# The expert stage's token rows transposed by DMA instead of by TensorE

**Trace summary.** The page is one execution under the profiler, slowest core; times in us unless marked ns, Lnnn a source line. Parts: engine busy times, 40 slices in busy tenths (PEclk is TensorE's granted clock), DMA queues, the critical chain, the costliest instruction groups (busy, mean ns, idle before and its releaser), DMA issues. The chain is left out here.

```text
span 2260.3 us, 41614 instructions
## 1 busy us (share of the span) xinstructions
PE 1830.4 (81%) x12055; PEld 1254.3 (55%) x12055; DVE 1364.6 (60%) x2853; ACT 1129.9 (50%) x1955; POOL 808.4 (36%) x1109
## 2 busy tenths in 40 slices
PE   2878789898998998999899897205999999999900
PEld 1434355555555555555555554204999999999900
DVE  5666777777777877877777774244333333333356
ACT  2245456555655655655555555034555555555523
POOL 5010111314323422332331333522444444444458
PEclk9789899999989989989989999557999999999955
DMA  5454545455355444444534531146222222222177
GB/s 183 81 148 118 125 91 131 88 115 122 86 114 103 104 99 99 127 76 99 139 77 111 117 80 31 36 159 210 65 65 68 66 64 65 65 68 66 59 231 261
DMA packets 158225, 237.91 MB, mean 105 GB/s; under 512 B 42384, under 2 KB 87312, under 8 KB 157840
## 3 DMA queue, kind: packets, MB, share of 16 engines
q1 hardware_dynamic: 109472, 127.36, 26.0%
q0 software_dynamic: 31600, 87.85, 12.6%
q10 hardware_dynamic: 17024, 20.97, 2.8%
HBM read 147.37 MB, written 88.74 MB: 104 GB/s over the span
## 5 line engine op out<-in xcount | busy, mean ns | idle before, releaser
L757 ACT ACTIVATE a_probs<-stp 128x512 f32<-128x512 f32 x1024 | 576.2, 597 | 584.2 <-PE stp L666 580.1
L936 DVE TENSOR_REDUCE a_mx<-sm 128x1 f32<-128x512 f32 x1024 | 686.0, 684 | 287.5 <-PE sm L659 283.1
L659 PE MATMUL sm<-k_st,q_st 96*128 96x512 f32 x1024 | 485.8, 477 | 107.4 <-DMA k_st<-qk_d 77.4
L659 PEld LDWEIGHTS sm<-k_st,q_st 96*128 96x128 f32 x1024 | 205.0, 200 | 424.7 <-issue 180.6
L666 PE MATMUL stp<-q_st,k_st 98*128 98x512 f32 x1024 | 425.6, 417 | 4.9 <-DMA q_st<-mt_d 3.4
L638 PE MATMUL cacc<-a_probs,v_aug 128*32 128x512 f32 x2048 | 298.7, 657 | 43.2 <-ACT a_ctx_t L700 41.9
L1340 DVE SCALAR_TENSOR_TENSOR e_h<-ps_u,u_scale,e_sg 128x512 f32<-128x512 f32 x144 | 108.1, 751 | 329.9 <-PE ps_u L1251 329.9
L1213 POOL DMA_INDIRECT pair_d<-e_yw,e_pair x144 | 141.9, 985 | 285.3 <-ACT e_yw L1316 259.9
L666 PEld LDWEIGHTS stp<-q_st,k_st 98*128 98x128 f32 x1024 | 205.5, 201 | 38.6 <-ACT a_probs L757 11.1
L451 POOL TENSOR_SCALAR a_rs<-a_st 128x4 f32<-128x4 f32 x48 | 10.9, 227 | 523.2 <-DVE a_st L774 523.2
L1205 POOL DMA_INDIRECT e_xg<-xn_d,e_pair x144 | 139.4, 968 | 95.9 <-DMA e_pair<-table_d 52.4
(11 more groups left out here) (218 smaller groups left out, 3145.9 us busy)
## 6 DMA issues: line engine op xcount, KB each, us to landing
q_st<-qk_d SPq DMA_DIRECT2D x192, 128.0 KB, 3.9
k_st<-qk_d SPq DMA_DIRECT2D x192, 128.0 KB, 5.5
qk_d<-a_qk_hi SPq DMA_DIRECT2D x64, 256.0 KB, 2.3
qk_d<-a_qk_lo SPq DMA_DIRECT2D x64, 256.0 KB, 2.7
f_acc<-pair_d SPq DMA_DIRECT2D x32, 512.0 KB, 6.3
y_d<-a_y POOLq DMA_DIRECT2D x16, 512.0 KB, 4.4
a_xp<-in_L_attn_hidden_states POOLq DMA_DIRECT2D x16, 512.0 KB, 5.6
a_yp<-y_d POOLq DMA_DIRECT2D x16, 512.0 KB, 6.3
```

The costliest lines, as they stand in the source:

```text
L659: te.matmul(sm[r % 2][:], q_st[0:KR, ga, j, r * P:(r + 1) * P], k_st[0:KR, ga, j, :], start=True, stop=True).then_inc(sm_full, 1)
L757: sc.activation(probs[:, j % 2, r, :], stp[r % 2][:], ACT.Exp, scale=HD ** -0.5).then_inc(exp_done, 1)
L936: ve.reduce_max(mx[:, ga % 2, 4 * j + r:4 * j + r + 1], sm[r % 2][:], AX_X).then_inc(max_done[r % 2], 1)
```

**Timings so far.**

| | us |
|---|---|
| median of 3 runs | 2273.55 |
| lowest, highest | 2270.01, 2285.2 |
| the profiled execution | 2262.08 |
| its span | 2260.3 |

**Reference program.**

```python
# L0_attn_hidden_states: (16, 512, 256) f32, 8192 tokens of width 256; 8 experts of hidden width 512, top 2
x = x + _layernorm(_attn_block(_layernorm(x), gamma, beta, W_qkv, b_qkv, W_out, b_out))
x = x + _layernorm(_L0_ffn_ref(_layernorm(x), router, gating, up, down))

def _L0_ffn_ref(x, router_kernel_DE, kernel_gating_EDF, kernel_up_EDF, kernel_down_EFD):
    probs_BSE = jax.nn.softmax(jnp.einsum('BSD,DE->BSE', x, router_kernel_DE))
    weights_BSK, indices_BSK = jax.lax.top_k(probs_BSE, 2)
    full_weights_BSE = ...                       # softmax of the two weights, on the chosen experts
    act_BSEF = jax.nn.silu(jnp.einsum('BSD,EDF->BSEF', x, kernel_gating_EDF))
    fuse_BSEF = act_BSEF * jnp.einsum('BSD,EDF->BSEF', x, kernel_up_EDF)
    down_BSED = jnp.einsum('BSEF,EFD->BSED', fuse_BSEF, kernel_down_EFD)
    return jnp.einsum('BSED,BSE->BSD', down_BSED, full_weights_BSE)
```

**Modification.** The transposes on TensorE, the copy on ScalarE, the identity in f16 and the PSUM tiles `ps_x` go. SyncE issues two `dma_start_transpose` a tile from the gathered rows `xg` to `x_t`, which has four buffers in place of two; TensorE waits for those transfers. A gather waits for the transposing transfers of the tile that used its buffer. SyncE loads the token lists five tiles ahead, in the same stream of instructions as the transfers.

```diff
--- before.py
+++ after.py
@@ -971,6 +971,8 @@
 U = 8
 RB = 4
 SUB = 2
+XT = 4
+PAIRS_AHEAD = 5
 TE = SUB * P
 DUMP = 2048
@@ -1140,22 +1142,20 @@
         pair = sb("pair", [P, U, SUB, 4], I32)
         xg = sb("xg", [P, 4, SUB, 512], F16)
-        x_t = sb("x_t", [P, 2, 4 * N], F16)
+        x_t = sb("x_t", [P, XT, 4 * N], F16)
         sg = sb("sg", [P, 2, 2 * N])
         h = sb("h", [P, 2, 2, 2 * N])
         h_t = sb("h_t", [P, 2, 2, 4 * N], F16)
         yw = sb("yw", [P, 4, SUB, 256])
-        ident16 = sb("ident16", [P, P], F16)
-        ps_x = [ctx.enter_context(nc.psum_tensor(f"ps_x{i}", [P, 4 * N], F16)) for i in range(2)]
         ps_g = [ctx.enter_context(nc.psum_tensor(f"ps_g{i}", [P, 2 * N], F32)) for i in range(2)]
         ps_u = [ctx.enter_context(nc.psum_tensor(f"ps_u{i}", [P, 2 * N], F32)) for i in range(2)]
         ps_y = [ctx.enter_context(nc.psum_tensor(f"ps_y{i}", [P, SUB, 256], F32)) for i in range(2)]
         pair_in = [sem(f"pair_in{k}") for k in range(U)]
         x_in, stored = [sem(f"x_in{k}") for k in range(4)], [sem(f"stored{k}") for k in range(4)]
-        xt_full, xt_free = sem("xt_full"), sem("xt_free")
+        xt_in = [sem(f"xt_in{k}") for k in range(XT)]
         g_full, u_full, sg_done, h_done = sem("g_full"), sem("u_full"), sem("sg_done"), sem("h_done")
-        passed, ident_done = sem("passed"), sem("ident_done")
+        passed = sem("passed")
         h_hi, h_lo = sem("h_hi"), sem("h_lo")
         y_full, yw_done = sem("y_full"), sem("yw_done")
@@ -1181,17 +1181,31 @@
         with nc.Block() as block:
             @block.sync
             def _(sp):
-                def body(i, k, o):
+                def pairs(i, k, o):
                     off = sp.value_load(R["tile_off"][0:1, bass.ds(i, 1)], min_val=0, max_val=E * RT - TE)
                     wait(sp, stored[k % 4], 16 * SUB * (2 * o + k // 4 - 1))
                     sp.dma_start(pair[:, k], table_d[bass.ds(off, TE), :].rearrange("(s p) c -> p s c", p=P)).then_inc(pair_in[k], 16)
+                def x_turn(i, k, o):
+
+                    sp.wait_ge(x_in[k % 4], 16 * SUB * (o * (U // 4) + k // 4 + 1))
+                    wait(sp, u_full, 2 * (i - XT + 1))
+                    for s in range(SUB):
+                        turned = x_t[:, k % XT, :].rearrange("p (c n) -> p c n", c=4)[:, :, s * P:(s + 1) * P]
+                        sp.dma_start_transpose(turned, xg[:, k % 4, s, :]).then_inc(xt_in[k % XT], 16)
+
                 def rows_ahead():
                     for n in range(ahead(T)):
                         sp.dma_start(R["x2_ahead"][:, n], x2_d[n * 512:(n + 1) * 512, :].rearrange("(t p) h -> p t h", p=P)).then_inc(R["x2_ahead_in"], 16)
+                def body(i, k, o):
+                    if there(i, PAIRS_AHEAD):
+                        pairs(i + PAIRS_AHEAD, (k + PAIRS_AHEAD) % U, o + (k + PAIRS_AHEAD) // U)
+                    x_turn(i, k, o)
+                for k in range(PAIRS_AHEAD):
+                    pairs(k, k, 0)
                 steps(sp, body, rows_ahead)
             @block.gpsimd
@@ -1199,7 +1213,8 @@
                 def gather(i, k, o):
                     pool.wait_ge(pair_in[k], 16 * (o + 1))
-                    wait(pool, xt_full, i - 3)
+                    if there(i, -4):
+                        pool.wait_ge(xt_in[k % XT], 16 * SUB * (2 * o + k // 4))
                     for s in range(SUB):
                         carry(pool, passed)
                         pool.indirect_dma_start(xg[:, k % 4, s, :], None, xn2_d,
@@ -1227,14 +1242,6 @@
             def _(pe):
                 te = nc.tensor
-                def x_turn(i, k, o):
-                    pe.wait_ge(x_in[k % 4], 16 * SUB * (o * (U // 4) + k // 4 + 1))
-                    wait(pe, xt_free, i - 1)
-                    for s in range(SUB):
-                        for c in range(4):
-                            last = te.transpose(ps_x[k % 2][:, c * N + s * P:c * N + (s + 1) * P], xg[:, k % 4, s, c * P:(c + 1) * P], ident16[:])
-                    last.then_inc(xt_full, 1)
-
                 def weight(part, e, at, width):
                     return R[part][:, bass.ds(e + at, width)]
@@ -1244,7 +1251,7 @@
                     for q in range(2):
                         out = ps[half][:, q * N:(q + 1) * N]
                         for c in range(2):
-                            x_hi, x_lo = (x_t[:, k % 2, (2 * a + c) * N:(2 * a + c + 1) * N] for a in range(2))
+                            x_hi, x_lo = (x_t[:, k % XT, (2 * a + c) * N:(2 * a + c + 1) * N] for a in range(2))
                             at = which * 1024 + c * F + (2 * half + q) * P
                             te.matmul(out, weight("hi", e, at, P), x_hi, start=(c == 0), stop=False)
                             te.matmul(out, weight("hi", e, at, P), x_lo, start=False, stop=False)
@@ -1271,19 +1278,15 @@
                     e = first_weight(i)
                     last_e = first_weight(i - 1) if there(i, -1) else None
                     for k in range(U):
-                        pe.wait_ge(xt_free, i + k + 1)
+                        pe.wait_ge(xt_in[k % XT], 16 * SUB * (o * (U // XT) + k // XT + 1))
                         project(i + k, k, e, 0, 0, ps_g, g_full, sg_done)
                         project(i + k, k, e, 1, 0, ps_u, u_full, h_done)
-                        if there(i, k + 1):
-                            x_turn(i + k + 1, (k + 1) % U, o + (k + 1) // U)
                         project(i + k, k, e, 0, 1, ps_g, g_full, sg_done)
                         project(i + k, k, e, 1, 1, ps_u, u_full, h_done)
                         next_e = first_weight(i + k + 1) if k < U - 1 else None
                         if there(i, k - 1):
                             down(i + k - 1, (k - 1) % U, last_e)
                         last_e, e = e, next_e
-                pe.wait_ge(ident_done, 1)
-                x_turn(0, 0, 0)
                 body(0, 0)
                 for o in range(1, NTL // U - 1):
                     body(o, o * U)
@@ -1293,11 +1296,6 @@
             @block.scalar
             def _(act):
                 sc = nc.scalar
-
-                def x_copy(i, k):
-                    act.wait_ge(xt_full, i + 1)
-                    wait(act, u_full, 2 * (i - 1))
-                    sc.activation(x_t[:, k % 2, :], ps_x[k % 2][:], ACT.Copy).then_inc(xt_free, 1)
                 def silu(i, k, half):
                     act.wait_ge(g_full, 2 * i + half + 1)
@@ -1318,20 +1316,16 @@
                 def body(i, k, o):
                     silu(i, k, 0)
-                    if there(i, 1):
-                        x_copy(i + 1, (k + 1) % 2)
                     silu(i, k, 1)
                     high(i, k)
                     if there(i, -1):
                         weighted(i - 1, (k - 1) % U, o if k >= 1 else o - 1)
-                x_copy(0, 0)
                 steps(act, body)
                 weighted(NTL - 1, U - 1, NTL // U - 1)
             @block.vector
             def _(dve):
                 ve = nc.vector
-                ve.tensor_copy(ident16[:], R["ident"][:]).then_inc(ident_done, 1)
                 def hidden(i, k, half):
                     dve.wait_ge(u_full, 2 * i + half + 1)
```

**After the run.** The kernel now needs 3.2% more time.

| | before | after |
|---|---|---|
| median | 2273.54 us | 2345.07 us |
| lowest, highest | 2270.01, 2285.2 | 2342.11, 2356.52 |
| span of the profiled execution | 2260.3 us | 2340.4 us |

The ratio after to before is 1.032 (95% interval 1.028 to 1.037): slower by 3.2%.

The account below looks back on a forecast made before the run. The prediction took TensorE, busy 100.00 of 100 us in the middle of the expert stage, to bound the kernel. 2273.5 less 32 (transposes) plus 3 (first tile) plus 9 (prefetch stall) gave about 2253 us, range 2238 to 2350.

Parts of the forecast that it names:

- the way named to the slower side: Expert stage: transposing transfers slow to issue or move, at 10 us a pair about 2410 us; slower by over 1%: 0.31.
- TensorE bounds the stage: Middle of the expert stage: TensorE busy 100.00 of 100 us, so only what leaves or enters its stream counts.
- the transposes' 0.44 us a tile, 32 us in all: TensorE's stream: eight transposes per tile of 256 tokens removed, 0.44 us each tile, 32 us over 72 tiles.
- ScalarE's copy of 1.02 us gives nothing: Behind each tile's transposes: removing the 1.02 us copy saves nothing, since ScalarE has room.
- A pair of transfers takes 3 to 5 us: SyncE's queue, each tile: two 128 KB transposing transfers, assumed 3 to 5 us a pair, fit the remaining 7.9 us.
- The gathers run three tiles ahead, so TensorE never waits: Each tile: with gathers three tiles ahead and pairs of 3 to 5 us, TensorE has no wait for transfers.
- The first tile waits 3 us longer: Start of the stage: a landing replaces eight transposes and a copy, some 3 us more.
- The prefetches cost a single stall of 9 us: After tile 7: twelve 512 KB prefetches delay tile 8's transposes, landing some 25 us later, needed in 16: about 9 us.

**Why the prediction was wrong.**

Forecast were 2253 us and more likely a gain than a loss; measured are 2345.07 us, 3.2% slower. The main cause is a wait ahead of the transfers in SyncE's own stream of instructions. SyncE loads the token list of tile i+5 before it issues the transposing transfers of tile i; the list goes into a ring of 8 buffers, so its load waits until the scatter of tile i-3 has landed. That scatter goes out at the start of the slot whose successor needs the transfers. Scatter, landing, list load, two issues and their landing take 8.8 us and more from the slot's start, and TensorE's own work on a tile is 7.86 us. With the lists four tiles ahead instead of five, the kernel took 2265.06 us; with a ring of 16 lists and still five ahead 85 us went as well (2329.5 to 2244.46 us, both with the prefetches spread); with six ahead it took 3054.41 us.

2345.07 us lies inside the stated range of 2238 to 2350 us, near its upper end. That is luck: the way named to the slower side was slow transfers, and the cause that came was not among those named.

Point by point:

- TensorE bounds the stage, and the transposes' 0.44 us a tile, 32 us in all, are on its path: right. A tile went from 8.31 to 7.86 us wherever TensorE did not wait, and with both causes of waiting taken away (the lists four ahead, the prefetches spread over the stage) the kernel was 30 us faster than the one before (2245.73 against 2275.63 us).
- ScalarE's copy of 1.02 us gives nothing: nothing contradicts it, as TensorE is busy throughout without it, and no run took it apart from the transposes.
- A pair of transfers takes 3 to 5 us: right. Issues take 1.25 us each, a transfer lands in 3.0 us, and from the first issue to TensorE it is 3.9 us. By the share of the DMA engines a pair takes more than a plain copy would seem to: 0.45 in 7.86 us against 0.23 in 8.31 us before is 1.6 us of all 16 engines for 256 KB, or 160 GB/s (an estimate, from busy shares). The Trainium skill, page "Advanced Engine Details and Errata", section "X-Bar Transpose (TRN2)", expects 350 to 400 GB/s; by this estimate the traces here do not agree, and the measurement decides.
- "The gathers run three tiles ahead, so TensorE never waits": this is the step that failed. It took the landing of the gather for what starts the transfers. The diff showed another: a list load with its own wait, in the same in-order stream, ahead of them. Before, that wait was harmless, for behind it SyncE had only further lists and, once, the prefetches to issue. In the kernel after, 52 waits of 0.4 to 3.4 us came of it, together 67.5 us, with the low clock behind some of the longer ones on top. The gathers are not three tiles of time ahead either: GpSimd issues them behind a scatter that trails TensorE by two tiles. In the kernel with the lists four ahead and the prefetches spread the second gather of a tile went out at 1841.14 us, its transfers at 1845.47 and its first product at 1851.49, so that only some 2 us were to spare even in the right order.
- The first tile waits 3 us longer: right, 2.6 us.
- The prefetches cost a single stall of 9 us: the mechanism was right, the term too small. The wait was 16.5 us, and spreading the loads over the stage saved 16 us with the lists five ahead and 19 us with four. The transfers behind the burst landed 25.8 us after its first issue, as forecast (25 us), but TensorE was out of work 9.3 us after it (1628.3) and not 16, because the transfers ran late already. That is not all of it: with the lists four ahead TensorE lasted 13.1 us from the burst's first issue and the landing took 27.5 us. The Trainium skill's page "DMA: Bandwidth & Descriptors", section "Queues, rings and completion order", says that each SDMA engine consumes the descriptors of a ring (one queue's on that engine) in order. The trace agrees in so far as the pair behind the twelve loads took 7.7 us from first issue to TensorE instead of 3.9. Of the 3.8 us more, 1.8 are issue (4.33 us instead of 2.5), and no run tells the order of the ring from the load on the engines.
- The way to the other side was put down to slow transfers, 2410 us at 10 us a pair (72 times 2 us on 2273.5 us is 2418 us; from the 8.31 us of a tile before, 10 us would be 1.7 us a tile more, 2395 us). The kernel did get slower, but by no slow transfer: they land in 3.0 us, the gathers in 2.9. Yet they are not free: with the lists four ahead, the prefetches spread and each transfer issued twice, TensorE waited again and the kernel took 2290.85 us instead of 2245.73.

**What to carry to other kernels.**

When an operation moves to an engine that only issues DMAs, read the whole stream of that engine: every wait in front of the operation is now a wait of the operation, also one that never cost anything because only early work stood behind it. Then follow the loop from consumer to consumer (matmul, scatter, buffer free, load, transfer, matmul) and set it against the time of one tile. How far ahead a load is issued and how many buffers its ring has belong together: one more ahead with the same ring pulls the wait one tile later.

**What the runs showed of the hardware.**

A transposing transfer of 128x512 f16 from SBUF to SBUF takes SyncE 1.25 us to issue and lands in 2.8 to 3.0 us, close to a gather of the same size; its load on the DMA engines (1.6 us of all 16 for 256 KB) was twice what its size would take at the 348 GB/s that the DMA engines moved during the prefetches of the kernel before (0.75 us). In the changed kernel TensorE's matmuls started every 0.21 us instead of 0.11, at a granted clock of 0.50 (the lower of the two levels), for 5.9 us behind a wait of 3.42 us. Behind one of 2.54 us they did so for 3.4 us, beginning 0.9 us after its end; behind one of 1.77 us not at all. The length of the wait alone does not decide it: behind 2.27 us the lower level came for 3.4 us, behind 2.26 us, elsewhere in the stage, it did not. With the lists six ahead and waits of 9.7 us in each tile the lower level cost 2.8 us a tile.
